# Masked diagonal key blocks left out of the weighted sum, with every second head pair in reversed token order

**Trace summary.** One profiled execution on the slowest core, in us unless ns is written; L12 is line 12 of the kernel. 1 busy time (PEld: TensorE's weight loads), 2 busy tenths in 40 slices (PEclk: granted clock), 3 DMA queues, 4 the chain that ended last, 5 costly groups with the idle time before them and its releaser, 6 DMA issues.

```text
span 1028.6 us, 25039 instructions
## 1 busy us (share of the span) xinstructions
PE 970.8 (94%) x9714; PEld 737.7 (72%) x9714; DVE 702.0 (68%) x2121; ACT 564.1 (55%) x1450; POOL 435.5 (42%) x391
## 2 busy tenths in 40 slices
PE   5887999999999999999999999999999999999978
PEld 3566897887887755675656769786978687868546
DVE  4889988988989942213223676866686668776864
ACT  3667778777778732212223465555556556655541
POOL 1221240340541711101002666775677567779710
PEclk9999999999999999999999999999999999999999
DMA  9250000000000002900002321322132213211202
GB/s 313 68 195 2 2 0 0 0 0 0 0 2 2 2 1 48 308 1 0 1 1 51 84 61 44 72 63 52 43 73 63 52 43 72 58 37 45 92 2 84
DMA packets 32812, 52.36 MB, mean 51 GB/s; under 512 B 7760, under 2 KB 17744, under 8 KB 31824
## 3 DMA queue, kind: packets, MB, share of 16 engines
q1 hardware_dynamic: 32720, 51.10, 18.0%
HBM read 21.98 MB, written 2.10 MB: 23 GB/s over the span
## 4 chain that ended last, share of the span: by engine, by line
PE 54%; DVE 4%; ACT 2%; issue 1%
PE quad L2102 12%; PE quad L2061 10%; PE quad L1705 8%; PE quad L2119 7%; PE quad L2005 6%; PE quad L2133 5%; PE quad L2197 1%; PE quad L2069 1%; PE quad L1591 1%; ACT act_probs L2366 1%; PE quad L2024 1%; DVE act_probs L2457 1%; DVE wq_wo L2471 1%; DVE x_pairs L2487 0%; ACT act_probs L2357 0%
## 5 line engine op out<-in xcount | busy, mean ns | idle before, releaser
L2709 POOL TENSOR_TENSOR act_probs<-act_probs,rden 128x512 f32<-128x512 f32 (+3 forms) x128 | 169.0, 1327 | 111.1 <-DVE rden L2476 111.1
L2357 ACT ACTIVATE act_probs<-act_probs,neg_max 128x256 f32<-128x256 f32 (+3 forms) x256 | 140.9, 553 | 83.3 <-DVE neg_max L2457 83.1
L2061 PEld LDWEIGHTS quad<-hT,ug_queries 128*128 128x128 f32 x1024 | 122.6, 192 | 14.1 <-issue 7.7
L2061 PE MATMUL quad<-hT,ug_queries 128*128 128x128 f32 x1024 | 124.7, 275 | 0.8 <-DVE act_probs L1720 0.5
L2457 DVE CUSTOM_DVE_ANT_0 act_probs<-quad,mask 128x256 f32<-128x256 f32 (+3 forms) x256 | 115.1, 485 | 0.3 <-issue 0.3
L1705 PE MATMUL quad<-hT,ug_raw_switch 128*128 128x512 f32 x256 | 113.9, 595 | 0.0
L1720 DVE SCALAR_TENSOR_TENSOR act_probs<-quad,ws_up,silu_keys 128x512 f32<-128x512 f32 x32 | 24.0, 750 | 97.1 <-ACT silu_keys L1715 97.1
L1715 ACT ACTIVATE silu_keys<-quad,ws_gate 128x512 f32<-128x512 f32 x32 | 22.0, 687 | 118.7 <-PE quad L1705 118.7
L1705 PEld LDWEIGHTS quad<-hT,ug_raw_switch 128*128 128x128 f32 x256 | 47.5, 190 | 55.1 <-issue 54.3
L2476 DVE RECIPROCAL rden<-den 128x2 f32<-128x2 f32 x128 | 20.3, 159 | 94.2 <-ACT act_probs L2357 94.0
L2102 PE MATMUL quad<-down_raw_out,ug_raw_switch 128*128 128x256 f32 (+3 forms) x256 | 79.5, 438 | 3.6 <-DVE neg_max L2457 3.6
(11 more groups left out here) (330 smaller groups left out, 2285.7 us busy)
## 6 DMA issues: line engine op xcount, KB each, us to landing
rope_swapped<-gate SPq DMA_DIRECT2D x120, 64.0 KB, 2.0
ug_raw_switch<-gate SPq DMA_DIRECT2D x60, 128.0 KB, 2.3
ug_raw_switch<-in_wmod SPq DMA_DIRECT2D x4, 512.0 KB, 7.4
x_pairs<-in_x SPq DMA_DIRECT2D x4, 512.0 KB, 8.0
x_rows<-x_pairs SPq DMA_DIRECT2D x8, 256.0 KB, 5.0
wq_wo<-in_wq_nopeT SPq DMA_DIRECT2D x1, 2048.0 KB, 8.5
wq_wo<-in_wo SPq DMA_DIRECT2D x1, 2048.0 KB, 13.2
ug_queries<-in_switch_w SPq DMA_DIRECT2D x1, 2048.0 KB, 7.6
```

Of the source, the lines that this page charges most:

```text
L2061: mm = nc.tensor.matmul(out[:, P * i:P * i + P], w[:, kt, HP * half + i, :], k.hT[:, kt, b, cols], start=(kt == 0), stop=(kt == KT - 1))
L2357: nc.scalar.activation(tile, tile, ACT.Exp, bias=neg_max[:, r, e:e + 1], scale=-1.0, accum_out=den[:, r, e:e + 1])\
L2709: nc.gpsimd.tensor_tensor(tile, tile, rden[:, t % RING, :].unsqueeze(2).to_broadcast([P, 2, cols]), ALU.mult)\
```

**Starting point.**

| | before |
|---|---|
| time, median of 3 runs | 1030.06 us |
| span of the profiled execution | 1028.6 us |
| TensorE busy | 970.8 us, 94% of the span |
| VectorE busy | 702.0 us, 68% |
| ScalarE busy | 564.1 us, 55% |
| GpSimd busy | 435.5 us, 42% |
| from 720 to 820 us: PE, DVE, ACT, POOL busy | 98.56, 70.74, 57.10, 67.40 us of 100 |
| granted TensorE clock from 420 us on | 1.00 |

**Computes.**

```python
qkv = hidden_states @ Wqkv
q, c_kv = jnp.split(qkv, [NH * D_QK], axis=-1)
q = q.reshape(b, s, NH, D_QK)
k = (c_kv @ Wk_up).reshape(b, s, NKV, D_QK)
v = (c_kv @ Wv_up).reshape(b, s, NKV, D_V)
...
q = jnp.concatenate([q_nope, _rope(q_rope, s)], axis=-1)
k = jnp.concatenate([k_nope, _rope(k_rope, s)], axis=-1)
...
scores = jnp.einsum('bqhd,bkhd->bhqk', q, k) * scale
causal = jnp.tril(jnp.ones((s, s), bool))
scores = jnp.where(causal[None, None], scores, jnp.finfo(scores.dtype).min)
probs = jax.nn.softmax(scores, axis=-1)
out = jnp.einsum('bhqk,bkhd->bqhd', probs, v).reshape(b, s, NH * D_V)
return out @ Wo
```

**Modification.** Every second pair of heads (the odd ones) keeps the 128 tokens of its query tile in reversed order: the projections read the tokens backwards, and the rope tables, now held in both orders, and the mask match. In an even pair quarter i of the rows then holds query block i, in an odd pair query block 3 - i. For block d of the four diagonal blocks, the sum takes for each quarter only the pairs whose queries see that block. The copy out of the sum is two operations, of which the one for the odd pairs turns the tokens round again. The cos table, twice as large, lies over constants that are no longer used in the attention.

```diff
+    EVERY, FORWARD, BACKWARD = slice(0, NP), slice(0, NP, 2), slice(1, NP, 2)
+    DIAGONAL = [[(i, EVERY if d <= min(i, ROWS - 1 - i) else FORWARD if d <= i else BACKWARD)
+                 for i in (0, 3, 1, 2) if d <= max(i, ROWS - 1 - i)] for d in range(ROWS)]
+    LAST_OF = [max(i, ROWS - 1 - i) for i in range(ROWS)]
...
+    def in_order(tokens, p):
+        return tokens[:, ::-1] if p % 2 else tokens
+
+    def mask_of(n, p):
+        q = batches[n][1]
+        return mask[:, q::-1, :] if p % 2 else mask[:, QT - q:QT + 1, :]
...
-                        mm = nc.tensor.matmul(out[:, P * i:P * i + P], w[:, kt, HP * half + i, :], k.hT[:, kt, b, cols],
+                        mm = nc.tensor.matmul(out[:, P * i:P * i + P], w[:, kt, HP * half + i, :], in_order(k.hT[:, kt, b, cols], i),
...
-                    for e in range(2):
-                        for i in range(ROWS):
-                            rows = slice(BLK * i, BLK * i + BLK)
-                            mm = nc.tensor.matmul(av[LORA * e:LORA * e + LORA, i, :], val[rows, b % 2, j, :], src[rows, j, e, :, :],
-                                                  start=(j == 0), stop=(j == blocks - 1))
+                    d = max(0, j - (blocks - ROWS))
+                    for i, pairs in DIAGONAL[d]:
+                        rows = slice(BLK * i, BLK * i + BLK)
+                        for e in range(2):
+                            out = av[LORA * e:LORA * e + LORA, i, :].rearrange("p (n c) -> p n c", c=BLK)
+                            mm = nc.tensor.matmul(out[:, pairs, :], val[rows, b % 2, j, :], src[rows, j, e, pairs, :],
+                                                  start=(j == 0), stop=(d == LAST_OF[i]))
...
-                for heads in [slice(0, NP)] if n < NB - 1 else [slice(0, HP), slice(HP, NP)]:
-                    nc.scalar.activation(to[:, heads], src[:, heads], ACT.Copy).then_inc(s["oT_taken"], 1)
+                for lo, hi in [(0, NP)] if n < NB - 1 else [(0, HP), (HP, NP)]:
+                    nc.scalar.activation(to[:, lo:hi:2], src[:, lo:hi:2], ACT.Copy)
+                    nc.scalar.activation(to[:, lo + 1:hi:2, ::-1, ::-1], src[:, lo + 1:hi:2], ACT.Copy).then_inc(s["oT_taken"], 1)
...
-                    nc.vector.tensor_tensor_reduce(probs[:, t % RING, e, 0:cols], score_bank[t % AHEAD][e][:, 0:cols],
-                                                   mask[:, L - cols:L], -QK_SCALE, 3e38, ALU.add, ALU.min,
+                    nc.vector.tensor_tensor_reduce(probs[:, t % RING, e, 0:cols].rearrange("p (w c) -> p w c", c=P),
+                                                   score_bank[t % AHEAD][e][:, 0:cols].rearrange("p (w c) -> p w c", c=P),
+                                                   mask_of(*divmod(t, NP)), -QK_SCALE, 3e38, ALU.add, ALU.min,
...
-                nc.vector.tensor_tensor(x, x, cos[:, cols].unsqueeze(1).to_broadcast([P, HP, P]), ALU.mult).then_inc(s["rope_turned"], 1)
+                x = x.rearrange("p (n o) c -> p n o c", o=2)
+                nc.vector.tensor_tensor(x, x, spread(cos[:, :, cols], [P, HP // 2, 2, P], 1), ALU.mult).then_inc(s["rope_turned"], 1)
...
-                nc.gpsimd.tensor_tensor(w, w, sin[:, cols].unsqueeze(1).to_broadcast([P, HP, P]), ALU.mult).then_inc(s["rope_swept"], 1)
+                w = w.rearrange("p (n o) c -> p n o c", o=2)
+                nc.gpsimd.tensor_tensor(w, w, spread(sin[:, :, cols], [P, HP // 2, 2, P], 1), ALU.mult).then_inc(s["rope_swept"], 1)
```

More of the change, by code:

```diff
@@ L91, in allocate_residents @@
     k.scale1 = [k.sbuf(f"scale1T{l}", [P, 6 * KT, B]) for l in range(2)]
-    k.gate_pairs = k.sbuf("gate_pairs", [P, PAIRS, D])
+    k.early = k.sbuf("gate_pairs", [P, 2 * L])
+    k.gate_pairs = k.early[:, 0:PAIRS * D].rearrange("p (i d) -> p i d", i=PAIRS)
     k.gates = [k.sbuf(f"gate{g}", [P, B, D]) for g in range(3)]
@@ L95, in allocate_residents @@
     k.wq_switch, k.w_vo = k.sbuf("ug_raw_switch", [P, 2 * KT * INTER]), k.sbuf("down_raw_out", [P, MT * D])
-    k.had, k.su_ug, k.su_dp = k.sbuf("hadamard", [P, P]), k.sbuf("su_ug", [P, KT]), k.sbuf("su_dp", [P, MT])
-    k.ws_up, k.ws_gate, k.ws_dp = k.sbuf("ws_up", [P, MT]), k.sbuf("ws_gate", [P, MT]), k.sbuf("ws_dp", [P, D])
+    k.had, k.su_ug, k.su_dp = k.early[:, L:L + P], k.sbuf("su_ug", [P, KT]), k.sbuf("su_dp", [P, MT])
+    k.ws_up, k.ws_gate, k.ws_dp = k.sbuf("ws_up", [P, MT]), k.sbuf("ws_gate", [P, MT]), k.early[:, L + P:L + P + D]
     k.silu_keys, k.act_probs = k.sbuf("silu_keys", [P, NKV * L]), k.sbuf("act_probs", [P, MT * L])
@@ L1408, in add_out @@
                 pool.wait_ge(s["proj_taken"], c + 2)
-                nc.gpsimd.tensor_tensor(add[:], add[:], k.gate_pairs[:], ALU.mult).then_inc(s["proj_gated_s"], 1)
+                nc.gpsimd.tensor_tensor(add[:], add[:], k.gate_pairs, ALU.mult).then_inc(s["proj_gated_s"], 1)
                 pool.wait_ge(s["proj_gated_s"], c + 1)
@@ L1474, in pool_program @@
             ffn.fly_down(pool, down_spare)
-            nc.gpsimd.tensor_tensor(k.gates[0][:], k.gates[0][:], k.ws_dp[:].unsqueeze(1).to_broadcast([P, B, D]), ALU.mult)\
+            nc.gpsimd.tensor_tensor(k.gates[0][:], k.gates[0][:], k.ws_dp.unsqueeze(1).to_broadcast([P, B, D]), ALU.mult)\
                 .then_inc(ffn.down_flown, 1)
@@ L1679, in fold @@
                 src, out = self.up_sum[w][:, 2 * hf:2 * hf + 2, :], bank[:].rearrange("p (b c) -> p b c", b=2)
-        k.nc.tensor.matmul(out, k.had[:], src, start=True, stop=True).then_inc(self.had_made, 1)
+        k.nc.tensor.matmul(out, k.had, src, start=True, stop=True).then_inc(self.had_made, 1)
     def take_fold(self, act, f, bank):
@@ L1817, in allocate_rest @@
     k.w_ckv, k.wk_rope = k.sbuf("w_ckv", [P, KT, LORA]), k.sbuf("wk_rope", [P, P])
-    k.cos, k.sin, k.mask = k.sbuf("rope_cos", [P, L]), k.sbuf("rope_sin", [P, L]), k.sbuf("mask", [P, L])
+    k.cos, k.sin, k.mask = k.early[:].rearrange("p (o l) -> p o l", o=2), k.sbuf("rope_sin", [P, 2, L]), k.sbuf("mask", [P, QT + 1, P])
     k.ckvT, k.val = k.sbuf("ckvT", [P, 2, L]), k.sbuf("latent_rows", [P, 2, L // BLK, LORA])
@@ L1926, in stage_rest @@
     wq_loads = ((wqn, "wq_nopeT"), (k.wkn[:], "wk_nopeT"), (k.wv[:], "wv_upT"), (wo, "wo"), (w_rope, "w_rope"))
-    tables = [(mask[:], I["mask"]), (k.w_ckv[:], I["w_ckv"][:, :, 0:LORA]), (cos[:], I["rope_cos"]), (sin[:], I["rope_sin"])]
+    tables = [(mask[:], I["mask"]), (k.w_ckv[:], I["w_ckv"][:, :, 0:LORA]), (cos, I["rope_cos"]), (sin[:], I["rope_sin"])]
     for f in range(2):
@@ L2481, in rotate_query @@
                 x = rope_x[n][:, half].rearrange("p (n c) -> p n c", n=HP)
-                nc.vector.tensor_tensor(x, x, cos[:, cols].unsqueeze(1).to_broadcast([P, HP, P]), ALU.mult).then_inc(s["rope_turned"], 1)
+                x = x.rearrange("p (n o) c -> p n o c", o=2)
+                nc.vector.tensor_tensor(x, x, spread(cos[:, :, cols], [P, HP // 2, 2, P], 1), ALU.mult).then_inc(s["rope_turned"], 1)
             def rotate_key(b, f):
                 dve.wait_ge(key_swapped[f], MOVE * (b + 1))
-                nc.vector.tensor_tensor(key_x[b][:, f], key_x[b][:, f], cos[:], ALU.mult).then_inc(s["key_turned"], 1)
-                nc.vector.tensor_tensor(key_w[b][:, f], key_w[b][:, f], sin[:], ALU.mult).then_inc(s["key_turned"], 1)
+                nc.vector.tensor_tensor(key_x[b][:, f], key_x[b][:, f], cos[:, 0], ALU.mult).then_inc(s["key_turned"], 1)
+                nc.vector.tensor_tensor(key_w[b][:, f], key_w[b][:, f], sin[:, 0], ALU.mult).then_inc(s["key_turned"], 1)
             def take_value(b, half):
@@ L2874, in rope_tables @@
     cos, sin = np.cos(angle), np.sin(angle) * sign
-    out = {"rope_cos": np.tile(cos, (2, 1)).astype(np.float32), "rope_sin": np.tile(sin, (2, 1)).astype(np.float32)}
+    out = {}
+    for name, table in (("rope_cos", cos), ("rope_sin", sin)):
+        table = np.tile(table, (2, 1)).astype(np.float32)
+        out[name] = np.stack([table, table.reshape(P, QT, P)[:, :, ::-1].reshape(P, L)], axis=1)
     out["parity"] = np.tile(np.kron(np.eye(S2, dtype=np.float32), np.ones((FH, 1), np.float32)), (P // ROW, 1))
     out["diagonal"] = np.tile(np.eye(BLK, dtype=np.float32), (P // BLK, 1))
-    out["mask"] = np.concatenate([np.zeros((P, L - P), np.float32), np.triu(np.full((P, P), -1e30, np.float32), 1)], axis=1)
+    diagonal = np.triu(np.full((P, P), -1e30, np.float32), 1)
+    out["mask"] = np.concatenate([diagonal[::-1], np.zeros((P, L - P), np.float32), diagonal], axis=1).reshape(P, QT + 1, P)
     return out
```

**Estimate beforehand.** The prediction took TensorE to bound the attention loop. About 9 us from shorter sums, less 1.5 for copies and 1 for gaps, gave 6.5 to 8 us net: 1022.5 us, between 1016 and 1030.

**After the run.** Run time stayed within half a per cent, down by 0.28%.

Over 12 runs each, the changed kernel takes 1029.24 us (1024.53 to 1031.62) and the kernel before 1031.53 us (1028.35 to 1034.34). The ratio is 0.9972, with a 95% interval of 0.9959 to 0.9985: by the ratio the change is worth 2.9 us (2.3 by the medians), where the forecast had 7.6.

A forecast was written before the change was run, and what follows sets the result against it.

The forecast's parts named there:

- a sum is limited by the columns it streams: Weighted sum, four diagonal blocks: columns per row group fall from 1024 to 640, saving 0.66 us per tile, counted as 0.55 to 0.6.
- the instructions set a limit: Weighted sum: instructions fall only from 64 to 56, so a limit per instruction could eat the gain.
- the second copy out: Copy out of the sum: two copies at 594 ns each add 0.17 us, at most 2.7 us over 16, about half showing.
- only 1 us of the gain falls into the gaps in which VectorE and ScalarE are late: Attention loop: 1 us of the gain is lost where VectorE and ScalarE are late.
- what comes off TensorE comes off the end: Loop over attention tiles: TensorE is busy 98.56 of 100 us, so its savings should shorten the kernel.
- the other side: Projections: reversed reads at half speed double half of 1024 matmuls, adding 62 us, about 1085 us; slower had 0.09.

The follow-up runs named there:

- the lightened pair: Kernel before and changed kernel, each with GpSimd's extras of the last three tiles and key rotations of sequences 1 to 3 on 32 columns: 1027.82 and 1020.18 us.

**Why the prediction was too hopeful.**

**The main cause.** TensorE saves 0.63 us in each of 16 tiles, 10.1 us, but the kernel gains only 2.9 us (ratio 0.9972), because much of the saving falls where other engines set the pace. The largest single loss, by the times about half of the missing 7 us, is the one in the 14th tile, where GpSimd has extra work for the last layer and was nearly always busy already (34.90 of 36 us before). With the sums shorter, a product of VectorE that normally takes 0.67 us starts late and is held up to 4.08 us behind four GpSimd operations in a row. TensorE then waits 2.04 us for VectorE, and its granted clock is 0.72 on average over 5 us, so that 16 matmuls take 2.95 us, not 1.79. With GpSimd's extras cut to 32 columns the changed kernel drops from ratio 0.9972 to 0.9931, while the kernel before stays at 0.9994, and the stall and the low clock there are gone. The change is then worth 0.63 points in place of 0.28.

**Right: that a sum is limited by the columns it streams.** The forecast priced four diagonal blocks at 1.77 us and took 0.375 of that, 0.66 us, lowered to 0.55 to 0.6 us in case the instructions set a limit. The trace shows 0.63 us: 5.41 to 4.77 us over 12 blocks, 1.98 to 1.35 us over four. The number of instructions fell by only 8 of 64 and did not hold it back. With the short sums put alone into the old kernel the time was 1028.18 us, ratio 0.9972, the whole effect of the change.

**A little too dear, by the trace: the second copy out.** It was priced at 0.17 us a tile as if the two copies ran one behind the other, at most 2.7 us in all, of which 1.5 us were counted. The trace shows them overlapping, 0.1 us longer on the chain than the one copy (0.60 and 0.50 against 1.02 us). With the change complete but for the short sums the kernel took 1031.15 us, ratio 1.0005 (0.9986 to 1.0023), so copies, tables and reversed reads together cost nothing that the runs resolve, but 1.5 us is not ruled out.

**Wrong: that only 1 us of the gain falls into the gaps in which VectorE and ScalarE are late.** This is the step that failed. It should have been about 7 us. The forecast took TensorE's 98.56 of 100 us between 720 and 820 us as good for the whole loop, assumed that what comes off TensorE comes off the end, and named VectorE and ScalarE but not GpSimd. But that share leaves 1.4 us in 100 at which other engines already decide, and these places absorb gains made in front of them. Three kinds are in the traces. First, the stall above: from the 14th to the 15th sum the kernel takes 27.47 us in place of 25.69, although a sum saves 0.63 us, so 2.4 us are lost. Second, the fourth tile of each sequence but the last, where VectorE also rotates the keys: from its sum to the next one the old kernel takes 22.14, 22.06 and 22.05 us, the new one 21.98, 23.36 and 22.02, where a full gain would give 21.4 to 21.5; 3.0 us are lost there. Third, the sum of the 15th tile sits in a stretch of VectorE's: from it to the 16th sum VectorE is busy for 18.20 of 18.64 us before and 18.36 of 18.63 us after, and nothing is gained. With both the extras and the key rotations light, the change is worth 6.7 us by the ratios and 7.6 by the medians. The forecast had also put nothing down for the clock. Executions of the kernel before with a mean granted clock of 0.997 or more were 3 us faster than its others (1029.0 and 1032.0 us, 15 and 18 of them), and none of the 12 of the changed kernel reached that clock: an estimate of 1.4 us of the loss (3 us times 15 of 33), part of it the slow matmuls after the stall.

**Right: the other side did not come.** Reversed reads at half speed would have given 1085 us. The 1024 projection matmuls took 125.8 us against 124.7.

**Open.** Of the 10.1 us, 2.5 to 3.4 do not show even in the lightened pair; in its traces the stretches behind two of the three fourth tiles stay the same (21.04 and 21.04 us, 21.03 and 21.03), and so does the one behind the 15th (18.18 and 18.19). The largest loss in a fourth tile (23.36 us) stood again, at 23.36 us, in the changed kernel with GpSimd's extras light, but was 22.15 us in the kernel with the short sums alone, and no run shows what brings it about. With the key rotations light too it is 21.04 us. Lighter key rotations gained as much before as after in the times, which speaks against them as a cause. In the traces, though, the first 13 tiles shrank by 2.6 us before and by 5.0 us after. Why the transfer before the stall landed late, why the stall lasts through four GpSimd operations in one kernel and one in the other, and why the kernels with short sums never had the higher mean clock was not tried.

**The form of the stall.** The product starts while GpSimd is in the first of four operations, does not get done between them, and ends 0.55 us after the last, close to its usual 0.67 us. The Trainium skill, "SBUF — State Buffer", section "SBUF: two separate sides", says that VectorE and GpSimd share one pair of ports, and that the one that starts first holds it for its whole instruction while the other is fully blocked, for VectorE operations with two SBUF inputs among others, against a GpSimd operation that reads SBUF. The product has two such inputs, and the trace agrees as far as a blocked operation goes. A hold for one instruction does not by itself give a stall through four, and no run here shows the ports.

**What to carry to other kernels.**

A TensorE that is busy for 98% of a loop does not mean that a gain of 1% on it arrives: look at each place where it waits, and at which engines are full just there, since a shorter run of TensorE work in front of it gives the others less time to catch up. Filler work that an engine off the path does "for free" was free only at the old pace; after the path is shortened it has to be placed again. To see whether a gain is missing or hidden, lighten the suspected work in the kernel before and in the kernel after, and compare the two differences.

**What the runs showed of the hardware.**

- A VectorE operation with two inputs in SBUF was held up behind four GpSimd operations in a row, 4.08 us for a median of 0.67. In the kernel before, the same operation met GpSimd too and took 1.22 us:

```profile
937.69 1.22 DVE L2482 TENSOR_TENSOR gate<-gate,rope_cos 128x512 f32<-128x512 f32 x1 [0.79 <-DMA rope_swapped<-gate]
```

- Matmuls on 32 rows and 64 columns of the array got shorter nearly in step with the columns of their moving operands: 64 instructions of 256 columns took 1.98 us, and 56 instructions, of which 24 have 256 columns and 32 have 128, took 1.35 us. That is 0.68 of the time for 0.625 of the columns.
- TensorE reads a moving operand backwards at the speed of a forward one: 277 against 275 ns on average over 1024 matmuls, of which half are reversed.
- The span from the 16th sum to the end differed by 3 us between the traces of two kernels with the same length of sums (48.1 and 51.2 us), with a granted clock of 1.00 and 0.92 from 990 us on. Of 57 executions with the full sums 25 had a mean granted clock of 0.997 or more over the whole program, of 31 with the short sums none, so a single pair of traces says little about such a stretch.
